# Attention on one core: the visits of the values spread over more slots, the bank of a difference released by ScalarE's Relu, and the maxima split on GpSimd

### Which function is being tuned?

```python
h = _layernorm(x, ln1_g, ln1_b)
q = (h @ Wq).reshape(Bb, Ss, H, Dh)
k = (h @ Wk).reshape(Bb, Ss, H, Dh)
v = (h @ Wv).reshape(Bb, Ss, H, Dh)
scores = jnp.einsum('bqhd,bkhd->bhqk', q, k) / jnp.sqrt(jnp.float32(Dh))
attn = jax.nn.softmax(scores, axis=-1)
ctx = jnp.einsum('bhqk,bkhd->bqhd', attn, v).reshape(Bb, Ss, Dd)
```

### Which lines change?

The 11 visits of a chunk become 14, most of them one unit each, one slot apart. The Relu pairs move to units 2, 5, 8, 12 and 15. The bank that holds a difference may be written again once ScalarE's Relu has read it, where TensorE waited for VectorE's sum before (`max_pair`). GpSimd forms the high and low parts of the negated maxima in three small operations ahead of its third difference of a chunk; VectorE keeps the maximum over the units (slot 0) and the transpose (slot 6), where it had four steps in slots 0 to 3. `DVE_UNITS` and `DVE_PLACES` are empty, so that VectorE's new function `low` never runs.

```diff
--- before.py
+++ after.py
@@ -58,12 +58,16 @@
 ROW_DMAS = 16 * 2 * MROWS * (P // SQ)
 
 FULL_UNITS = (3, 6, 9, 12, 15)
-POOL_UNITS = tuple(t for t in range(UNITS) if t not in FULL_UNITS)
-VISITS = ((0, 1), (3,), (2, 4), (6,), (5, 7), (9,), (8, 10), (12,), (11, 13), (15,), (14,))
-SLOTS = (10, 12, 14, 15, 16, 18, 19, 20, 22, 23, 24)
+DVE_UNITS = ()
+LOW_UNITS = tuple(t for t in range(UNITS) if t not in FULL_UNITS)
+POOL_UNITS = tuple(t for t in LOW_UNITS if t not in DVE_UNITS)
+DVE_PLACES = {}
+VISITS = ((0, 1), (3,), (2,), (4,), (6,), (5,), (7,), (9,), (8,), (10,), (12,), (11,), (13, 14), (15,))
+SLOTS = (10, 12, 13, 14, 15, 16, 17, 18, 19, 20, 21, 22, 23, 24)
 COPY_SLOT, TURN_SLOT = 8, 11
-RELU_PAIRS = (1, 4, 7, 10, 14)
-FINISH_SLOTS = (0, 1, 2, 3)
+RELU_PAIRS = (2, 5, 8, 12, 15)
+FINISH_SLOTS = (0, 6)
+MAX_PLACE = 2
 RING_BLOCKS = 2 * UNITS + 1
 TURN_BLOCK = 2 * TURN_SLOT + 2
 SPLIT_OPS = 5 + len(FULL_UNITS)
@@ -482,8 +486,9 @@
         zeros = sb("zeros", [P, TILES, DH])
         gather = sb("gather", [P, P])
         probs = sb("probs", [P, UNITS, 2, CHUNK])
-        probs_low = sb("probs_low", [P, len(POOL_UNITS), 2, CHUNK], F16)
+        probs_low = sb("probs_low", [P, len(LOW_UNITS), 2, CHUNK], F16)
         no_max = sb("no_max", [P, TPC])
+        neg_max = sb("neg_max", [P, TPC])
         excess = sb("excess", [P, CHUNK])
         unit_max = sb("unit_max", [P, 2, TPC, 2 * KCH])
         tile_max = sb("tile_max", [P, TPC])
@@ -501,10 +506,10 @@
         head_in, q_in = sem("head_in"), sem("q_in")
         v_ready, v_chain = sem("v_ready"), sem("v_chain")
         s_done, exp_done, pv_done = sem("s_done"), sem("exp_done"), sem("pv_done")
-        pool_low_done = sem("pool_low_done")
+        pool_low_done, dve_low_done = sem("pool_low_done"), sem("dve_low_done")
         m_done, m_read, excess_ready = sem("m_done"), sem("m_read"), sem("excess_ready")
-        unit_set, tile_max_done, high_done, low_done, max_ready = (
-            sem("unit_set"), sem("tile_max_done"), sem("high_done"), sem("max_low_done"), sem("max_ready"))
+        unit_set, tile_max_done, max_split, max_ready = (
+            sem("unit_set"), sem("tile_max_done"), sem("max_split"), sem("max_ready"))
         rows_in = sem("rows_in")
         o_copied, o_turned = sem("o_copied"), sem("o_turned")
         dve_passed, pool_passed = sem("dve_passed"), sem("pool_passed")
@@ -616,11 +621,23 @@
                 ch.wait()
                 pool.sem_inc(v_ready, 1)
 
-            def split_probs(i):
+            def split_max(n):
+
+                pool.wait_ge(max_ready, n)
+                pool.wait_ge(tile_max_done, n + 1)
+                nc.gpsimd.tensor_tensor(neg_max[:, :], no_max[:, :], tile_max[:, :], ALU.subtract).then_inc(max_split, 1)
+                nc.gpsimd.tensor_tensor(max_parts[:, 0, 0:TPC], no_max[:, :], tile_max[:, :], ALU.subtract).then_inc(max_split, 1)
+                pool.wait_ge(max_split, n * 3 + 2)
+                nc.gpsimd.tensor_tensor(max_parts[:, 1, 0:TPC], neg_max[:, :], max_parts[:, 0, 0:TPC].bitcast(F32), ALU.subtract
+                                        ).then_inc(max_split, 1)
+
+            def split_probs(i, more=True):
 
                 for t in POOL_UNITS:
+                    if more and t == POOL_UNITS[MAX_PLACE]:
+                        split_max(i + 1)
                     pool.wait_ge(exp_done, i * UNITS + (t + 1))
-                    nc.gpsimd.tensor_tensor(probs_low[:, POOL_UNITS.index(t), :, :], probs[:, t, :, :],
+                    nc.gpsimd.tensor_tensor(probs_low[:, LOW_UNITS.index(t), :, :], probs[:, t, :, :],
                                             high_view[:, t, :, :, 1], ALU.subtract).then_inc(pool_low_done, 1)
 
             def split_chunks(lo, hi):
@@ -629,6 +646,13 @@
 
             for h in range(2):
                 split_v(h, h)
+            pool.wait_ge(unit_set, 3)
+            pool.wait_ge(tile_max_done, 1)
+            nc.gpsimd.tensor_tensor(neg_max[:, :], no_max[:, :], tile_max[:, :], ALU.subtract).then_inc(max_split, 1)
+            nc.gpsimd.tensor_tensor(max_parts[:, 0, 0:TPC], no_max[:, :], tile_max[:, :], ALU.subtract).then_inc(max_split, 1)
+            pool.wait_ge(max_split, 2)
+            nc.gpsimd.tensor_tensor(max_parts[:, 1, 0:TPC], neg_max[:, :], max_parts[:, 0, 0:TPC].bitcast(F32), ALU.subtract
+                                    ).then_inc(max_split, 1)
             split_chunks(0, CHUNKS + 1)
             with pool.Fori(0, HEADS // 2 - 1) as pair:
                 ch.enter(pair, 2 * SPLIT_OPS)
@@ -640,7 +664,8 @@
                     with pool.Fori(1, CHUNKS + 1) as qc:
                         split_probs(pool.snap((h + 1) * CHUNKS + qc))
                 ch.leave(HEADS // 2 - 1)
-            split_chunks((HEADS - 1) * CHUNKS + 1, RING)
+            split_chunks((HEADS - 1) * CHUNKS + 1, RING - 1)
+            split_probs(RING - 1, False)
 
         @block.tensor
         def _(pe):
@@ -659,7 +684,10 @@
                 key = CHUNK * (t % KCH)
                 for k, at in enumerate((0, TOP_ROW)):
                     b = block_of(t, k)
-                    if c * RING_BLOCKS + b > 2:
+                    if k == 1 and (t - 1) % UNITS in RELU_PAIRS and t - 1 != TURN_SLOT and c * UNITS + t > 0:
+                        done = sum(r < t for r in RELU_PAIRS)
+                        pe.wait_ge(excess_ready, it * (PAIR * len(RELU_PAIRS)) + (c * len(RELU_PAIRS) + done))
+                    elif c * RING_BLOCKS + b > 2:
                         pe.wait_ge(m_read, it * (PAIR * RING_BLOCKS) + (c * RING_BLOCKS + b - 2))
                     ring = kd_ring if k == 0 and t in RELU_PAIRS else k_ring
                     nc.tensor.matmul(m_ps[:, b % 3, :], q_stage[at:at + SROWS, col:col + P],
@@ -684,14 +712,16 @@
                 for t in VISITS[visit]:
                     if t in POOL_UNITS:
                         pe.wait_ge(pool_low_done, i * len(POOL_UNITS) + (POOL_UNITS.index(t) + 1))
+                    if t in DVE_UNITS:
+                        pe.wait_ge(dve_low_done, i * (2 * len(DVE_UNITS)) + 2 * (DVE_UNITS.index(t) + 1))
                     first, final = t == VISITS[0][0], t == VISITS[-1][-1]
                     if t in FULL_UNITS:
                         for k in range(2):
                             last = nc.tensor.matmul(o_ps[V_COLS * k:V_COLS * k + V_COLS, :],
                                                     v_full[:, par, FULL_UNITS.index(t), k, :], probs[:, t, k, :],
-                                                    start=False, stop=False)
+                                                    start=False, stop=final)
                         continue
-                    for n, part in enumerate((high_view[:, t, :, :, 1], probs_low[:, POOL_UNITS.index(t), :, :])):
+                    for n, part in enumerate((high_view[:, t, :, :, 1], probs_low[:, LOW_UNITS.index(t), :, :])):
                         for k in range(2):
                             last = nc.tensor.matmul(o_ps[V_COLS * k:V_COLS * k + V_COLS, :],
                                                     v_parts[:, par, first_tile(t) + 2 * k, :], part[:, k, :],
@@ -809,20 +839,17 @@
                     dve.wait_ge(m_read, n * RING_BLOCKS + RING_BLOCKS)
                     nc.vector.tensor_reduce(tile_max[:, :], unit_max[:, b, :, :], AX.X, ALU.max).then_inc(tile_max_done, 1)
                 if step == 1:
-                    dve.wait_ge(tile_max_done, n + 1)
-                    nc.vector.scalar_tensor_tensor(max_parts[:, 0, 0:TPC], tile_max[:, :], -1.0, no_max[:, :],
-                                                   ALU.mult, ALU.add).then_inc(high_done, 1)
-                if step == 2:
-                    dve.wait_ge(high_done, n + 1)
-                    nc.vector.scalar_tensor_tensor(max_parts[:, 1, 0:TPC], tile_max[:, :], -1.0,
-                                                   max_parts[:, 0, 0:TPC].bitcast(F32), ALU.mult, ALU.subtract
-                                                   ).then_inc(low_done, 1)
-                if step == 3:
-                    dve.wait_ge(low_done, n + 1)
+                    dve.wait_ge(max_split, n * 3 + 3)
                     nc.vector.transpose(max_turned[:, :, :].rearrange("p r n -> p (r n)"),
                                         max_parts[:, :, :].bitcast(F32).rearrange("p r n -> p (r n)")).then_inc(max_ready, 1)
 
-            def chunk(n, b, ahead=True, finish=True, turn=True, stores=None):
+            def low(i, t, k):
+
+                dve.wait_ge(exp_done, i * UNITS + (t + 1))
+                nc.vector.tensor_tensor(probs_low[:, LOW_UNITS.index(t), k, :], probs[:, t, k, :], high_view[:, t, k, :, 1],
+                                        ALU.subtract).then_inc(dve_low_done, 1)
+
+            def chunk(n, b, ahead=True, finish=True, turn=True, stores=None, current=True):
 
                 for t in range(UNITS):
                     if ahead:
@@ -835,13 +862,15 @@
                         if not ahead:
```

(8 more changed lines are left out.)

### What did one profiled run look like?

One profiled execution on the slowest core, in us unless ns is written; L12 is line 12 of the kernel. 1 busy time (PEld: TensorE's weight loads), 2 busy tenths in 40 slices (PEclk: granted clock), 3 DMA queues, 4 the chain that ended last, 5 costly groups with the idle time before them and its releaser, 6 DMA issues. The chain is left out here.

```text
span 4734.2 us, 80747 instructions
## 1 busy us (share of the span) xinstructions
PE 4110.2 (87%) x21172; PEld 1951.4 (41%) x21172; DVE 2870.3 (61%) x5778; ACT 2803.7 (59%) x3421; POOL 3356.3 (71%) x1877
## 2 busy tenths in 40 slices
PE   7569999999999999999999999999999983499991
PEld 4333333333333333333333333333333343499991
DVE  3447666667666666766766777667666644133335
ACT  1226766667666666666666777667666641255550
POOL 0017787777778777877777787778787764788875
PEclk8778999999999999999998999999999995799995
DMA  2331101010101010110101010101010024344433
GB/s 79 124 104 20 19 9 21 9 19 10 19 9 20 9 19 9 21 19 9 21 9 19 9 20 9 20 10 19 10 20 9 9 77 157 123 139 139 139 116 116
DMA packets 145755, 205.72 MB, mean 43 GB/s; under 512 B 43537, under 2 KB 108433, under 8 KB 140177
## 3 DMA queue, kind: packets, MB, share of 16 engines
q1 hardware_dynamic: 127072, 173.76, 13.5%
q0 software_dynamic: 6336, 16.79, 1.1%
q10 hardware_dynamic: 12144, 12.06, 0.7%
HBM read 134.59 MB, written 66.85 MB: 43 GB/s over the span
## 5 line engine op out<-in xcount | busy, mean ns | idle before, releaser
L623 POOL TENSOR_TENSOR probs_low<-probs 128x1024 f16<-128x1024 f32 x1408 | 2636.7, 1893 | 803.2 <-ACT probs L761 799.6
L761 ACT ACTIVATE probs<-s_ps 128x1024 f32<-128x1024 f32 x2048 | 2070.6, 1024 | 656.6 <-PE s_ps L673 652.6
L795 DVE TENSOR_REDUCE unit_max<-m_ps 128x1 f32<-128x512 f32 x2816 | 1799.6, 684 | 510.1 <-PE m_ps L665 483.5
L665 PE MATMUL m_ps<-k_ring,q_stage 48*128 48x512 f32 x3456 | 1134.3, 440 | 261.7 <-DVE unit_max L789 152.3
L673 PE MATMUL s_ps<-q_stage,k_ring 50*128 50x512 f32 x4096 | 1037.1, 488 | 15.5 <-issue 15.2
L673 PEld LDWEIGHTS s_ps<-q_stage,k_ring 50*128 50x128 f32 x4096 | 400.3, 189 | 1020.6 <-ACT probs L761 541.2
L665 PEld LDWEIGHTS m_ps<-k_ring,q_stage 48*128 48x128 f32 x3456 | 535.7, 195 | 623.0 <-DVE unit_max L789 318.1
L789 DVE CUSTOM_DVE_ANT_0 excess<-m_ps,excess 128x512 f32<-128x512 f32 x640 | 442.6, 692 | 571.6 <-ACT excess L748 559.0
L690 PE MATMUL o_ps<-probs,v_full 128*64 128x512 f32 x2560 | 735.7, 654 | 0.0
L748 ACT ACTIVATE excess<-m_ps 128x512 f32<-128x512 f32 x640 | 380.8, 595 | 449.9 <-PE m_ps L665 449.6
L696 PE MATMUL o_ps<-probs,v_parts 128*64 128x512 bf16 x2816 | 594.9, 419 | 0.5 <-ACT probs L761 0.3
(11 more groups left out here) (194 smaller groups left out, 3588.9 us busy)
## 6 DMA issues: line engine op xcount, KB each, us to landing
w_in<-in_W SPq DMA_DIRECT2D x46, 1024.0 KB, 4.9
q_stage<-max_turned SPq DMA_DIRECT2D x2048, 0.5 KB
q_stage<-qs_dram SPq DMA_DIRECT2D x768, 32.0 KB, 1.8
k_ring<-ks_dram SPq DMA_DIRECT2D x96, 128.0 KB, 4.3
slots_dram<-zero_rows SPq DMA_DIRECT2D x24, 512.0 KB, 6.5
rows_e<-slots_dram SPq DMA_DIRECT2D x24, 512.0 KB, 3.9
y_slots_dram<-y_out ACTq DMA_DIRECT2D x23, 512.0 KB, 4.2
qs_dram<-parts SPq DMA_DIRECT2D x16, 512.0 KB, 2.8
```

Of the source, the lines that this page charges most:

```text
L623: nc.gpsimd.tensor_tensor(probs_low[:, POOL_UNITS.index(t), :, :], probs[:, t, :, :], high_view[:, t, :, :, 1], ALU.subtract).then_inc(poo ...
L665: nc.tensor.matmul(m_ps[:, b % 3, :], q_stage[at:at + SROWS, col:col + P], ring[at:at + SROWS, par, key:key + CHUNK], start=True, stop=Tru ...
L761: nc.scalar.activation(probs[:, t, :, :], s_ps[:, t % 2, :, :], ACT.Exp).then_inc(exp_done, 1)
L795: nc.vector.tensor_reduce(unit_max[:, b, qt, 2 * j + k:2 * j + k + 1], m_ps[:, block_of(t, k) % 3, :], AX.X, ALU.max).then_inc(m_read, 1 + ...
```

### How long did it take before?

| | before |
|---|---|
| median of 3 runs | 4734.73 us (4732.57 to 4735.77) |
| profiled execution, time and span | 4736.03 us, span 4734.2 us |
| TensorE busy (matmuls) | 4110.2 us, 87% |
| GpSimd busy | 3356.3 us, 71% |
| VectorE busy | 2870.3 us, 61% |
| ScalarE busy | 2803.7 us, 59% |
| from 1000 to 3000 us: PE, POOL, DVE, ACT busy | 1857.89, 1561.43, 1388.97, 1380.33 us |
| same stretch, granted clock of TensorE | 0.96 |

### Did it help?

The edit saved 7.8% of the run time.

The kernel after takes 4367.99 us (median of 4 runs, 4362.63 to 4370.22) against 4735.25 us before on the same chip (4732.57 to 4742.77). The ratio is 0.922, 95% interval [0.9204, 0.9236]: 367 us or 7.8% faster. The likeliest case of the prediction was 4415 us.

What follows compares the result with a forecast made beforehand. Handing on between engines, with in-order TensorE held by banks not yet free, was taken as the bound. 2.4 + 1.7 - 0.9 = 3.2 us at best, taken as 2.5, times 128 is 320 us: 4415 us, range 4290 to 4600.

Steps and rivals of the forecast that it cites:

- 2.5 us a chunk: Attention loop: net time taken off each of 128 chunks, lowered from 3.2 us at best; 320 us in all.
- No engine fills a chunk: Attention loop, 27.4 us a chunk: GpSimd's differences make 20.8 us, VectorE's maxima 15.0 us; handing on between engines bounds it.
- The wait of the weight loads for VectorE's sum: TensorE's weight loads behind the sum over a relu pair: 178.4 us, 2.4 us a chunk, removed.
- The half-clock stretch: TensorE after a 1.18 us stall: 3.5 us at clock 0.52, about 1.7 us shorter at full clock; good part back.
- Three more visits: Entries to the values in each chunk: 0.30 us of issue each, about 0.9 us a chunk added.
- The even schedule: Even visits in the attention loop: should matter less than the bank; no size of its own given.
- VectorE's small split of the maxima: Two small VectorE splits, one of 0.717 us, leave the stretch where TensorE stands; GpSimd's idle time holds their successors.
- The way to the slower side: GpSimd lags splitting the next head's values, holding VectorE's transpose, banks and TensorE: about 4850 us; chance of slower 0.10.
- 0.7 us was taken off by judgement: Per chunk, 3.2 us at best was taken as 2.5, as VectorE may starve or lag at single slots.

### Why was the prediction right, and which of its terms were not?

The main cause of the 367 us is that TensorE no longer stands behind VectorE's sum over a Relu pair, for a bank that this sum does not read, and no longer drops to the 1.2 GHz clock behind that stand. In 2,000 us of the kernel before, the matmuls stood idle for the sum 73 times, once a chunk, and the mean granted clock was 0.96:

```profile
PE m_ps L665 <- DVE unit_max L789: 85.6, 73, 1.2
```

The early release of the bank removes both. With it alone the kernel before went from 4736 to 4463 us, 273 us of the 367, and the mean clock to 1.00. The schedule brought another 86 us on top of it (4463 to 4377 us). The split of the maxima on GpSimd brought nothing that can be told from zero once the other two were in (4377 against 4368 us, with overlapping intervals), and nothing alone (ratio 1.0 [0.9988, 1.0012]).

These shares hold for this order of the parts. The new schedule with GpSimd's split but without the release already took 4505 us, 231 us less than before, and the release then brought 137 us. There the weight loads still waited for the sum, but in 375 short waits of at most 0.4 us where the longest had been 1.6, the matmuls did not stand idle for it, and the mean clock was 0.99. So the release is enough for most of the gain, but it is not the only way to break up the long stand.

The prediction was 4415 us from 2.5 us a chunk. The attention loop gave 27.25 - 24.36 = 2.9 us a chunk. Step by step:

- No engine fills a chunk, and the handing on of banks between them bounds the loop: right for GpSimd and VectorE, but TensorE was left out of the reckoning. Its matmuls were busy for 1857.89 of 2,000 us, 93%, and for 1969.22 us, 98%, in the kernel after. Idle time between them fell from 142 to 31 us, or by 1.6 us a chunk, and the busy time by another 1.3 us a chunk. Mean durations of the large operations of GpSimd, VectorE and ScalarE did not move.
- The wait of the weight loads for VectorE's sum, 178.4 us in 2,000 us or 2.4 us a chunk, goes: right that it goes, and oversized. It is gone from the waits of the kernel after. But the matmuls themselves stood idle for the sum for 85.6 us only, 1.2 us a chunk, as a part of each weight load's wait falls under matmuls that are still in flight. With the release alone 51.3 us of waiting for the Relu stood in its place, and the whole gain, clock included, was 273 / 128 = 2.1 us a chunk.
- The half-clock stretch was put at 1.7 us a chunk, of which "a good part" should come back. Mis-sized: it was taken from a single 3.5 us stretch. The mean granted clock of 2,000 us was 0.96 before, and at 0.04 below full that is at most 0.04 x 27.25 = 1.1 us a chunk; after it is 0.98, or 0.5 us. About 0.6 us came back. With the release alone the mean was 1.00, so of that run's 2.1 us a chunk at most 1.1, by this estimate, is the clock, and at least 1.0 the stand itself; no run separates them. The clock rose without the release too, to 0.99 with the new schedule and GpSimd's split, so it follows the long stand and not the semaphore. The Trainium skill ("TensorE: Matmul & The Clock Gate", "What's actually happening") describes such a gate with two clocks, 1.2 and 2.4 GHz, that follows TensorE's own activity. By that rule, the trace agrees: TensorE had stood 1.18 us until 2006.89, and from 2008.00 the clock of the next 3.5 us had a mean of 0.52 (the 1.2 GHz level).
- Three more visits should cost 0.9 us a chunk at 0.30 us each. The price of one held (193.1 us over 652 entries to split visits, 0.30 us), but not the total: "issue" waits ahead of the value matmuls, split and full together, were (136.5 + 116.7) / 73 = 3.5 us a chunk before and (193.1 + 113.5) / 82 = 3.7 us after. The entries cost about 0.3 us. Why so little is not shown; part of the answer is that more of them now wait for GpSimd's low part (33.2 us over 90, where it was 16.6 us over 48).
- The even schedule was held to matter less than the bank: so it is when the release comes first (86 against 273 us), and not when it comes last (the schedule brings 237 us on top of GpSimd's split, 4742 to 4505 us, and the release then 137). With the schedule alone the kernel is 0.8% slower (ratio 1.008 [1.0049, 1.0111]). The reason is a mechanism that the prediction did not see: VectorE's small split of the maxima, 0.717 us on average, was called small work, and it is mostly a wait inside the instruction for GpSimd. In the kernel with the schedule alone the two steps took 1651 and 1226 ns, ending where GpSimd's 1893 ns differences ended; the sum of the Relu pair stood behind them and TensorE's bank behind the sum. Replaced by steps with one operand they took 146 and 152 ns and the kernel went from 4784 to 4494 us; moved to GpSimd, to 4505 us. The release takes the sum out of that chain; with it in place the steps took 498 and 740 ns, and their cost cannot be told from zero.
- The schedule also shortened a wait for which the prediction had no term. The weight loads waited for VectorE's plain maxima 141.3 us over 73 chunks before (1.9 us a chunk), 176.8 us over 79 with the release alone (2.2), and 57.1 us over 82 in the kernel after (0.7). That this is where its 86 us come from is likely, but not shown.
- The way to the slower side was that GpSimd falls behind after the split of a head's values, VectorE's transpose waits for it, and the stall that starts the slow clock moves there. It did occur, at every second change of head: 5 waits and 11.9 us in 2,000 us. Behind each, TensorE stood for about 1.6 us and then ran at the 1.2 GHz level, for up to 14 us:

```profile
DVE max_turned L843 <- POOL max_parts L631: 11.9, 5, 2.4
```
```profile
1766.76 0.24 DVE L843 STREAM_TRANSPOSE max_turned<-max_parts 128x64 f32<-128x64 f32 x1 [2.37 <-POOL max_parts L631]
...
1767.63 0.50 PE L693 MATMUL m_ps<-k_ring,q_stage 48*128 48x512 f32 x1 [1.64 <-DVE unit_max L825]
```
```profile
1768.00:1782.00 14.00, 14.00 (x41) 4.67 (x42) 6.33 (x13) 5.71 (x7) 11.68 (x7) 0.51 0.02 4
```

The five half-clock stretches behind these waits add up to some 51 us; with the 8 us of standing that is, as an estimate, at most 51 / 2 + 8 = 34 us in 2,000 us, 0.4 us a chunk, so this way was open and narrow. With VectorE's split in the same schedule these waits are absent and the mean clock is 0.99, and yet the time is the same (4377 us): what GpSimd's split gave elsewhere is not resolved.

The forecast came near partly by luck. The wait for the sum, the clock and the price of the visits were all put higher than they measured, the last with the opposite sign, 0.7 us was taken off by judgement, and the shorter wait for the plain maxima had no term. What remains open is how the gain of the schedule divides between the visits and the new places of the Relu pairs; no run separated them.

### What carries over to other kernels?

Free a bank when its own reader is done, and not when the chain of work that follows has ended: an in-order engine that waits for the bank pays for every step of that chain, here 273 us for one semaphore in the old schedule, and 137 us in the new one. A small operation whose mean time is several times its minimum may be waiting for something inside the instruction: look at what runs on the other engines when it ends. And parts of a change that look independent may not be: the new schedule was a loss of 0.8% alone, and a gain of 86 us behind the release and of 237 us behind GpSimd's split.

### What did the runs show of the hardware?

A step of VectorE with two operands in SBUF, 4 elements per partition, took from 0.16 to 1.88 us, and the long ones ended together with a GpSimd difference of 1893 ns. In 2,000 us of the schedule alone 130 such steps took over 0.4 us, and 127 of them ended within 0.06 us of the end of a difference. The two steps before, and the first with the schedule alone (ns, min/median/max):

```profile
L813 DVE SCALAR_TENSOR_TENSOR max_parts<-tile_max,no_max x73: 156/157/1275, 1020.1 to 2993.3; 128x4 fp32r<-128x4 f32 x73
L817 DVE SCALAR_TENSOR_TENSOR max_parts<-tile_max,max_parts x73: 219/733/1164, 1021.4 to 2994.6; 128x4 fp32r<-128x4 f32 x73
```
```profile
L813 DVE SCALAR_TENSOR_TENSOR max_parts<-tile_max,no_max x72: 299/1870/1884, 1016.6 to 2999.7; 128x4 fp32r<-128x4 f32 x72
```

Steps of the same size that read one operand (TENSOR_REDUCE) took 146 and 152 ns on average at the same place, and VectorE's sum over a Relu pair, with one operand in PSUM and one in SBUF, kept 689 to 692 ns on average in the kernels before, after and with the schedule alone. The Trainium skill ("SBUF — State Buffer", "SBUF: two separate sides") says that the port pair which VectorE and GpSimd share is an exclusive lock, taken among others by a VectorE operation with two SBUF inputs against a GpSimd operation that reads SBUF; whichever starts first holds it for its whole instruction, and the other blocks. The runs agree with it: with the schedule alone the steps took 1651 and 1226 ns with two operands, and 146 and 152 ns with one.
